# Scales of x ahead of the weights' scales, and one product by C moved from VectorE to GpSimd, in a Mamba and FP4-FFN kernel on 8 cores

## The chip, the cores and the metric

The kernel runs on all 8 cores of one Trainium2 chip. Each core handles 2 of the 16 sequences (512 tokens of 128 numbers) and has all weights; the cores don't talk to each other. The metric is the device time in microseconds (us) of the slowest core. The engines are TensorE (PE), VectorE (DVE), ScalarE (ACT), GpSimd (POOL) and SyncE (SP, which only issues DMAs here). Die 0 holds cores 0 to 3, die 1 holds cores 4 to 7.

## What is computed

A layer norm, then a Mamba block and an FP4-quantised FFN on the same normalised input, added to x:

```python
def mamba(x, ...):                                  # per sequence: 256 steps, 256 channels, 16 states
    x_in, z = split(x @ in_proj_w.T, 2)
    x_in = silu(causal_conv4(x_in) + conv_b)        # 4 taps, each channel by itself
    delta_in, B, C = split(x_in @ x_proj_w.T)
    delta = softplus(delta_in @ dt_proj_w.T + dt_proj_b)
    A = -exp(A_log)
    for t: h = exp(delta * A) * h + delta * B * x_in      # [256, 16]
           y = sum_over_states(h * C) + D * x_in
    return (y * silu(z)) @ out_proj_w.T

def q(x):                                           # blocks of 16 along the last axis
    scale = max(max|x| / 6, 1e-12)
    return round_to_fp4_grid(x / scale) * scale

def ffn(x):
    h = silu(q(x) @ q(w_gate).T) * (q(x) @ q(w_up).T)     # 128 -> 352
    return q(h) @ q(w_down).T

xn = layernorm(x)
out = x + mamba(xn) + ffn(xn)
```

## The kernel before

The work is written out by hand for each engine; every wait on a semaphore stands in the code, and each engine runs its instructions in the order of the text. Channels lie on the partitions, in two halves of 128; tokens lie along the free axis (512). A scan over the tokens is one VectorE instruction for one state of one half (`scan`, L564, instruction at L573), so there are 32 of them, in 8 groups of 4: group n is half n // 4 and states 4 (n mod 4) to 4 (n mod 4) + 3. Scan (n, j) needs exp(delta A) of its state from ScalarE (`expo`, L332, instruction at L345), written to a PSUM bank that becomes free when an earlier scan is done, and the input term `dbx` = u times B with u = delta x_in, made by VectorE for group 0 (L562) and by GpSimd in two instructions a group after that (`times_b`, L708, instruction at L718).

Before the scans:

- SP loads x, then `xp_nat`, `in_nat`, `conv_col`, the FFN weights and the small things (L277 to L291). All DMAs of SP stand in one queue.
- VectorE makes the layer norm (L473 to L492, the result is `xn`). TensorE transposes `in_nat` (`turn`, instruction at L789, into `y_ps`), then `xn` (L817), multiplies x_proj by dt_proj (`delta_weights`, L812) and multiplies the transposed `xn` by the input weights (`product`, instruction at L795). What is transposed is copied out of PSUM by ScalarE.
- The convolution of half 1 is done by VectorE: one scaling (L515) and three multiply-adds that each add to the one before (L520, `conv_x`, semaphore `conv_step`), from `misc_ps`. The convolution of half 0 is done by TensorE, with the taps folded into the weights (four products, L837, recorded at L795 as `misc_ps<-xnT,convT`). ScalarE applies silu to each (L391, L394), which gives `x_in`.
- From `x_in`, TensorE makes the rows of B and C (L843, `bcT`) and delta (L848, recorded at L795, `deltaT`). ScalarE makes `dt` with softplus, VectorE u (L547), and the scans start.
- The quantisation has an order of its own. For each quantised thing, VectorE takes the largest of each block of 16 (`largest`, L235) and makes the scale, its reciprocal and a slightly smaller reciprocal (`small_scale` L232, `small_rcp` L233, `small_shrink` L234; `scales`, L494, does all four in a row). GpSimd multiplies by the reciprocal (`by_rcp`, L236), VectorE rounds in three operations (`exponent` L237, `step_up` L240, `step_off` L241), GpSimd multiplies by the scale (`by_scale`, L243). `qx_scale` and `qx` belong to x, `ffn_scale` and `fp_quotients` to the FFN weights. The semaphore `qx_v` counts VectorE's steps on x, `qw_v` those on the weights, `qx_p` and `qw_p` GpSimd's.

While the scans run, TensorE transposes each group's states (`turn_states`, L743, instruction at L754), ScalarE copies them to `hT` (`move_turned`, L348, instruction at L352) and TensorE sums them with C (`sum_states`, L770, instruction at L777). The FFN runs in between; its output products are `out_ffn` (L894, instruction at L898), for token tiles 0 to 3.

The last group (n = 7) is summed in another way: its four states are multiplied by rows of C (`times_c`, L582, instruction at L589; the rows stand in `c_rows`, a part of `b_rows`). Rows 2 and 3 of C have silu(z) multiplied in by GpSimd first (L735, semaphore `c_gated`). Products 0 and 1 are added by GpSimd (L738, semaphore `added_p`), 2 and 3 by VectorE in two token halves (L670). TensorE joins y of half 1 from the sum and from the groups before (`join_y`, L916, instructions at L919 and L922); VectorE gates it (L673); the output products (`out_mamba`, L901, instruction at L903) take y of half 0 (`yg[:, 0]`), products 2 and 3 (`prod[:, 2]`) and y of half 1 (`yg[:, 1]`); VectorE adds the result to x (L676), and SP stores it.

These lines set the order at the end on VectorE and GpSimd:

```python
if n == 7 and j == 1:          # VectorE, behind scan (7, 1)
    times_c(0)
    times_c(1)
...
pool.wait_ge(multiplied, 2)    # GpSimd, behind the gating of C
pool.tensor_tensor(prod[:, 0, :], prod[:, 0, :], prod[:, 1, :], ALU.add).then_inc(added_p, 1)
```

## Time and profile before

| what | us |
|---|---|
| median of 3 runs | 88.09 (87.54 to 88.56) |
| the profiled execution, its own time | 88.25 |
| its span on the slowest core (core 0) | 86.5 |
| spans of the 8 cores | 83.8 to 86.5 |
| busy on core 0: PE, DVE, ACT, POOL | 72.4, 72.6, 57.6, 53.9 |

The profile is one execution, recorded by the hardware profiler on all cores; times in it count from the first instruction of the core. The page shows the slowest core, core 0; other cores were asked for where the prediction says so. An instruction's start is recorded when the engine takes it up, so its duration can hold a wait for something that isn't a semaphore, and neighbours on one engine overlap by some hundredths.

### The profile page before, as it was taken

How to read it: one execution, taken by the hardware profiler on the slowest of the kernel's cores; microseconds unless marked ns; L12 is line 12 of the kernel's file. 1: busy time of each engine (PE TensorE's matmuls, PEld its weight loads, DVE VectorE, ACT ScalarE, POOL GpSimd, SP SyncE). 2: the span in 40 equal slices, each digit the busy share in tenths (PEclk: the TensorE clock that was granted, in tenths of full speed). 3: DMA queues.
4: the chain of work that ended last, by engine and by line, in shares of the span. 5: the costliest groups of instructions: out<-in, count | busy, mean ns of one | idle time of the engine just before them, and what ended most of it. 6: DMA issues, size and time to landing. Idle time of an engine off the chain costs nothing.

```text
span 86.5 us, 1546 instructions; the slowest of 8 cores (83.8 to 86.5 us)
## 1 busy us (share of the span) xinstructions
PE 72.4 (84%) x587; PEld 49.2 (57%) x587; DVE 72.6 (84%) x105; ACT 57.6 (67%) x103; POOL 53.9 (62%) x35
## 2 busy tenths in 40 slices
PE   2993999729999899986299999499579999899970
PEld 2360855114333545674279585284469989797960
DVE  0068189999944999999999989999998999999950
ACT  5012779165539999998786979485569999876000
POOL 5700007240993699893398899997299999945000
PEclk9999999996599999999965999999999999999999
DMA  0978940000118789734995000085000000000004
GB/s 18 293 196 217 408 168 8 0 0 0 30 49 226 224 186 272 173 121 176 392 401 226 9 8 0 0 250 235 0 8 0 0 0 0 8 0 0 0 0 121
DMA packets 6258, 9.56 MB, mean 111 GB/s; under 512 B 1510, under 2 KB 4556, under 8 KB 6124
## 3 DMA queue, kind: packets, MB, share of 16 engines
q1 hardware_dynamic: 5980, 9.22, 33.2%
q10 hardware_dynamic: 272, 0.26, 0.9%
q8 instruction: 4, 0.07, 0.4%
q14 instruction: 2, 0.02, 0.1%
HBM read 8.07 MB, written 1.41 MB: 110 GB/s over the span
## 4 chain that ended last, share of the span: by engine, by line
PE 39%; DVE 28%; ACT 11%; issue 8%; DMA 7%; SPq 4%; ACTq 0%; DVEq 0%
DVE hs L573 11%; PE misc_ps L795 7%; PE turn_ps L754 7%; DMA fp_values<-in_L_ffn_w_down 7%; ACT hT L352 5%; PE y_ps L777 4%; ACT dA_ps L345 4%; PE y_ps L795 3%; PE turn_ps L795 3%; PE y_ps L843 3%; PE misc_ps L903 2%; DVE conv_x L520 2%; DVE dbx L562 2%; DVE fp_quotients L241 2%; PE misc_ps L783 2%
## 5 line engine op out<-in xcount | busy, mean ns | idle before, releaser
L718 POOL TENSOR_TENSOR dbx<-u,b_rows 128x1024 f32<-128x1024 f32 x14 | 33.0, 2388 | 5.1 <-DMA b_rows<-bc_rows_dram 5.1
L573 DVE TENSOR_TENSOR_SCAN hs<-dA_ps,dbx 128x512 f32<-128x512 f32 x30 | 35.2, 1208 | 0.5 <-ACT dA_ps L345 0.3
L345 ACT ACTIVATE dA_ps<-dt,A_col 128x510 f32<-128x510 f32 x30 | 20.7, 703 | 5.9 <-DVE hs L573 5.9
L754 PE MATMUL turn_ps<-ident,hs 128*128 128x128 f32 x112 | 16.8, 296 | 5.8 <-DVE hs L573 5.4
L754 PEld LDWEIGHTS turn_ps<-ident,hs 128*128 128x128 f32 x112 | 14.4, 197 | 8.8 <-DVE hs L573 6.9
L352 ACT COPY hT<-turn_ps 128x512 f32<-128x512 f32 x28 | 15.3, 600 | 1.6 <-PE turn_ps L754 1.3
L236 POOL TENSOR_TENSOR fp_quotients<-fp_values,ffn_scale 128x1120 f32<-128x1120 f32 x1 | 2.1, 2095 | 9.8 <-DVE ffn_scale L234 9.8
L777 PE MATMUL y_ps<-hT,c_diag 128*32 128x128 f32 x224 | 8.2, 294 | 0.0
L777 PEld LDWEIGHTS y_ps<-hT,c_diag 128*32 128x32 f32 x224 | 6.5, 145 | 0.8 <-issue 0.2
L243 POOL TENSOR_TENSOR fp_quotients<-fp_quotients,ffn_scale 128x384 f32<-128x384 f32 (+1 forms) x3 | 3.3, 1096 | 3.3 <-DVE fp_quotients L241 3.3
L801 PE MATMUL misc_ps<-ident 128*128 128x512 f32 x4 | 3.8, 1101 | 1.5 <-POOL ident L684 1.5
L474 DVE BATCH_NORM_STATS2 stats<-x_sb 128x6 f32<-128x128 f32 x4 | 0.9, 282 | 4.8 <-DMA x_sb<-in_L_attn_x 4.8
L843 PE MATMUL y_ps<-x_in,bcT 128*128 128x512 f32 x4 | 2.6, 780 | 2.1 <-ACT x_in L391 2.1
L243 POOL TENSOR_TENSOR fp_quotients<-fp_quotients,qh_scale 128x1408 f32<-128x1408 f32 x1 | 2.6, 2593 | 2.3 <-DVE fp_quotients L241 2.3
L783 PE MATMUL y_ps<-ident 128*128 128x512 f32 x8 | 3.8, 593 | 0.0
L795 PE MATMUL misc_ps<-xnT,convT 128*128 128x512 f32 x8 | 3.7, 604 | 0.0
L795 PE MATMUL misc_ps<-xnT,inT 128*128 128x512 f32 x6 | 3.1, 626 | 0.3 <-DVE dbx L562 0.3
L783 PE MATMUL misc_ps<-ident 128*128 128x512 f32 x6 | 3.2, 636 | 0.0
L236 POOL TENSOR_TENSOR fp_quotients<-fp_values,qh_scale 128x1408 f32<-128x1408 f32 x1 | 2.6, 2597 | 0.8 <-DVE hs L573 0.8
L235 DVE TENSOR_REDUCE ffn_scale<-fp_values 128x70 f32<-128x1120 f32 x1 | 1.3, 1321 | 2.0 <-DMA fp_values<-in_L_ffn_w_down 2.0
L898 PE MATMUL misc_ps<-downT,hqT 128*128 128x128 f32 (+1 forms) x24 | 3.0, 274 | 0.0
L795 PE MATMUL y_ps<-x_in,deltaT 128*128 128x512 f32 x4 | 3.0, 892 | 0.0
(149 smaller groups left out, 133.2 us busy)
## 6 DMA issues: line engine op xcount, KB each, us to landing
b_rows<-bc_rows_dram SPq DMA_DIRECT2D x10, 512.0 KB, 7.1
c_diag_dram<-c_diag SPq DMA_DIRECT2D x1, 1024.0 KB, 6.5
c_diag<-c_diag_dram SPq DMA_DIRECT2D x1, 768.0 KB, 13.5
x_sb<-in_L_attn_x SPq DMA_DIRECT2D x1, 256.0 KB, 4.1
dtw_nat<-in_L_attn_dt_proj_w ACTq DMA_DIRECT2D x1, 256.0 KB, 3.9
xp_nat<-in_L_attn_x_proj_w SPq DMA_DIRECT2D x1, 256.0 KB, 5.1
in_nat<-in_L_attn_in_proj_w SPq DMA_DIRECT2D x1, 256.0 KB, 6.9
c_diag<-c_diag_dram SPq DMA_DIRECT2D x1, 256.0 KB, 5.8
```

Of the source, the lines that this page charges most:

```text
L236: by_rcp = lambda eng, sc, src, q: eng.tensor_tensor(blk(q), blk(src), wide(sc, 2), ALU.mult)
L243: by_scale = lambda eng, sc, q: eng.tensor_tensor(blk(q), blk(q), wide(sc, 1), ALU.mult)
L345: act.activation(cols(dA_bank(m)[:, :]), cols(dt[:, half, :]), ACT.Exp, scale=A_col[:, half, s:s + 1]).then_inc(exp_done, 1)
L352: act.copy(hT[:, n % 2, 4 * q:4 * q + 4, :].rearrange("p o d -> p (o d)"), turn_ps[q % 2][:, :]).then_inc(hT_moved, 1)
L573: dve.tensor_tensor_scan(out=hs[n % 3][:, TOK * j:TOK * j + TOK], data0=dA_bank(m)[:, :], data1=dbx[n % 3][:, j, :], initial=0.0, op0=ALU. ...
L718: pool.tensor_tensor(dbx[n % 3][:, 2 * p:2 * p + 2, :], u[:, half, :].unsqueeze(1).broadcast_to([P, 2, TOK]), b_rows[:, SG * sg + 2 * p:SG ...
L754: last = pe.transpose(turn_ps[q % 2][:, o * P:o * P + P], cols[:, 4 * q + o, :], ident[:, :])
L777: last = pe.matmul(y, lhsT=by_off(c_diag[:, sg, :])[:, off, :], rhs=hT[:, n % 2, off, :], start=False, stop=(n in (NSG - 1, STEPS - 2) and ...
L783: last = pe.matmul(bank_in[:, :], lhsT=ident[:, :], rhs=ident[:, :].unsqueeze(1).broadcast_to([P, TILES, P]), start=True, stop=True)
L795: last = pe.matmul(ps, lhsT=l, rhs=r, start=(k == 0), stop=(k == len(lhs) - 1))
L801: pe.matmul(misc_ps[0][:, :], lhsT=ident[:, :], rhs=ident[:, :].unsqueeze(1).broadcast_to([P, TILES, P]), start=True, stop=True)
L843: last = pe.matmul(y_ps[0][:, :], lhsT=bcT[:, k, :, :].rearrange("p r m -> p (r m)"), rhs=x_in[:, k, :], start=(i == 0), stop=(i == 1))
```

## The change

- **VectorE**: all four steps of the scales of x stand right behind the layer norm, ahead of the scales of the FFN weights. Before, only the largest of each block stood there, and the other three stood between the multiply-adds of the convolution.
- **GpSimd**: the product of x by its reciprocal goes ahead of that of the weights.
- **SP**: `in_nat` is loaded ahead of `xp_nat`. TensorE gets a wait for `xp_nat` of its own.
- **The last group**: the product of state 0 by C moves from VectorE to GpSimd, behind the gating of C and ahead of GpSimd's sum; the counts that are waited for go down by one (`multiplied`) or up by one (`added_p`).
- **ScalarE**: in group 7 the last exponential goes ahead of two copies of the transposed states.
- **TensorE**: the FFN output of tile 2 moves to the end of group 5; tile 3 stays in group 6. The half-0 output products of tiles 2 and 3 go between the last two sums of states instead of behind `join_y`.

```diff
@@ SP
             sp.dma_start(x_sb[:, :, :], x_t).then_inc(x_loaded, 16)
+            sp.dma_start(in_nat[:, :, :], in_proj_w.rearrange("(c p) k -> p c k", p=P)).then_inc(in_in, 16)
             sp.dma_start(xp_nat[:, :, :], x_proj_w[0:DI, :].rearrange("(c p) k -> p c k", p=P)).then_inc(xp_in, 16)
-            sp.dma_start(in_nat[:, :, :], in_proj_w.rearrange("(c p) k -> p c k", p=P)).then_inc(in_in, 16)
@@ ScalarE
                 expo(n, 2)
                 if n == 5:
                     move_yT(0)
-                if n == 7:
-                    move_turned(n - 1, 2)
-                    move_turned(n - 1, 3)
                 expo(n, 3)
                 if n == 0:
                     silus()
-                elif n < 7:
+                else:
                     move_turned(n - 1, 2)
                     move_turned(n - 1, 3)
@@ VectorE
             dve.wait_ge(ln_step, 16)
-            largest(dve, *X_[0:2]).then_inc(qx_v, 1)
+            scales(qx_v, X_[0], X_[1])
             dve.wait_ge(ffn_in, 16 * 5)
             dve.wait_ge(pad_zeroed, 2)
             scales(qw_v, ffn_scale, W_[1])
...
             for k in range(1, TAPS):
-                dve.wait_ge(qx_v, k)
-                (small_scale, small_rcp, small_shrink)[k - 1](dve, qx_scale).then_inc(qx_v, 1)
                 dve.wait_ge(conv_step, k)
...
             def times_c(j):
 
-                if j == 0:
+                if j == 1:
                     dve.wait_ge(c_rows_loaded, 16 * PAIRS)
...
                     if n == 7 and j == 1:
 
-                        times_c(0)
                         times_c(1)
...
             times_c(2)
             times_c(3)
-            dve.wait_ge(multiplied, 4)
+            dve.wait_ge(multiplied, 3)
@@ GpSimd
+            pool.wait_ge(qx_v, 4)
+            by_rcp(pool, *X_[0:3]).then_inc(qx_p, 1)
             pool.wait_ge(qw_v, 4)
             by_rcp(pool, *W_[0:3]).then_inc(qw_p, 1)
-            pool.wait_ge(qx_v, 4)
-            by_rcp(pool, *X_[0:3]).then_inc(qx_p, 1)
...
-            pool.wait_ge(multiplied, 2)
+            pool.wait_ge(scan_done, SG * (STEPS - 1) + 1)
+            pool.tensor_tensor(prod[:, 0, :], hs[(STEPS - 1) % 3][:, 0:TOK], c_rows[:, 0, :], ALU.mult).then_inc(added_p, 1)
+            pool.wait_ge(added_p, 1)
+            pool.wait_ge(multiplied, 1)
             pool.tensor_tensor(prod[:, 0, :], prod[:, 0, :], prod[:, 1, :], ALU.add).then_inc(added_p, 1)
@@ TensorE
             pe.wait_ge(moved_dtw, 1)
+            pe.wait_ge(xp_in, 16)
             for kb, c in ((0, 0), (0, 1), (1, 0)):
                 delta_weights(kb, c)
...
-                pe.wait_ge(added_p, 1)
+                pe.wait_ge(added_p, 2)
                 pe.matmul(y_ps[0][:, :], lhsT=ident[:, :], rhs=prod[:, 0, :], start=True, stop=False, skip_group_check=True)
...
                 if n == 6:
-                    out_ffn((2, 3))
+                    out_ffn((3,))
...
                     out_mamba(yg[:, 0, :], woT[:, 0, :], (0, 1))
+                    out_ffn((2,))
 
             sum_states(STEPS - 3)
+            out_mamba(yg[:, 0, :], woT[:, 0, :], (2, 3))
             sum_states(STEPS - 2)
             join_y()
-            out_mamba(yg[:, 0, :], woT[:, 0, :], (2, 3))
 
             for b in range(SEQS):
-                pe.wait_ge(multiplied, b + 5)
+                pe.wait_ge(multiplied, b + 4)
                 out_mamba(prod[:, 2, :], woT[:, 1, :], (2 * b, 2 * b + 1))
```

How it moves the instructions, at three places. First VectorE, from the end of the layer norm to the end of its convolution; `qx_scale` holds the scales of x, `ffn_scale` those of the weights, `conv_x` the convolution of half 1. Before:

```order
L235 TENSOR_REDUCE qx_scale<-xn 128x32 [waits ln_step]
L235 TENSOR_REDUCE ffn_scale<-fp_values 128x70 [waits pad_zeroed,ffn_in]
L232 TENSOR_SCALAR ffn_scale<-ffn_scale 128x70 [waits qw_v]
L233 RECIPROCAL ffn_scale<-ffn_scale 128x70 [waits qw_v]
L234 TENSOR_SCALAR ffn_scale<-ffn_scale 128x70 [waits qw_v]
L515 TENSOR_SCALAR conv_x<-misc_ps,conv_col 128x512 [waits conv_in,made_x]
L232 TENSOR_SCALAR qx_scale<-qx_scale 128x32 [waits qx_v]
L520 SCALAR_TENSOR_TENSOR conv_x<-misc_ps,conv_col,conv_x 128x2x255 [waits conv_step]
L233 RECIPROCAL qx_scale<-qx_scale 128x32 [waits qx_v]
L520 SCALAR_TENSOR_TENSOR conv_x<-misc_ps,conv_col,conv_x 128x2x254 [waits conv_step]
L234 TENSOR_SCALAR qx_scale<-qx_scale 128x32 [waits qx_v]
L520 SCALAR_TENSOR_TENSOR conv_x<-misc_ps,conv_col,conv_x 128x2x253 [waits conv_step]
```

And now (line numbers are those of the changed kernel):

```order
L235 TENSOR_REDUCE qx_scale<-xn 128x32 [waits ln_step]
L232 TENSOR_SCALAR qx_scale<-qx_scale 128x32 [waits qx_v]
L233 RECIPROCAL qx_scale<-qx_scale 128x32 [waits qx_v]
L234 TENSOR_SCALAR qx_scale<-qx_scale 128x32 [waits qx_v]
L235 TENSOR_REDUCE ffn_scale<-fp_values 128x70 [waits pad_zeroed,ffn_in]
L232 TENSOR_SCALAR ffn_scale<-ffn_scale 128x70 [waits qw_v]
L233 RECIPROCAL ffn_scale<-ffn_scale 128x70 [waits qw_v]
L234 TENSOR_SCALAR ffn_scale<-ffn_scale 128x70 [waits qw_v]
L512 TENSOR_SCALAR conv_x<-misc_ps,conv_col 128x512 [waits conv_in,made_x]
L515 SCALAR_TENSOR_TENSOR conv_x<-misc_ps,conv_col,conv_x 128x2x255 [waits conv_step]
L515 SCALAR_TENSOR_TENSOR conv_x<-misc_ps,conv_col,conv_x 128x2x254 [waits conv_step]
L515 SCALAR_TENSOR_TENSOR conv_x<-misc_ps,conv_col,conv_x 128x2x253 [waits conv_step]
```

The three small operations on `qx_scale` have left the convolution for the place ahead of the weights.

Second, TensorE's end, from the last sums of states (`y_ps<-hT,c_diag`) to the last output products (`misc_ps<-woT`). Before:

```order
L777 MATMUL y_ps<-hT,c_diag 32x128 [waits hT_moved]
L777 MATMUL y_ps<-hT,c_diag 32x128 x15
L777 MATMUL y_ps<-hT,c_diag 32x128 [waits hT_moved]
L777 MATMUL y_ps<-hT,c_diag 32x128 x15
L919 MATMUL y_ps<-dbx,ident 128x512 [waits added_p]
L922 MATMUL y_ps<-ident,yT 128x4x32 [waits yT_moved]
L922 MATMUL y_ps<-ident,yT 128x4x32 x3
L903 MATMUL misc_ps<-woT,yg 128x128 x2
L903 MATMUL misc_ps<-woT,dbx 128x128 [waits multiplied]
```

And now:

```order
L774 MATMUL y_ps<-hT,c_diag 32x128 [waits hT_moved]
L774 MATMUL y_ps<-hT,c_diag 32x128 x15
L901 MATMUL misc_ps<-woT,yg 128x128 x2
L774 MATMUL y_ps<-hT,c_diag 32x128 [waits hT_moved]
L774 MATMUL y_ps<-hT,c_diag 32x128 x15
L917 MATMUL y_ps<-dbx,ident 128x512 [waits added_p]
L920 MATMUL y_ps<-ident,yT 128x4x32 [waits yT_moved]
L920 MATMUL y_ps<-ident,yT 128x4x32 x3
L901 MATMUL misc_ps<-woT,dbx 128x128 [waits multiplied]
```

Two products on y of half 0 have moved from behind the join to between the two sums.

Third, GpSimd's end, from its last input terms (`dbx<-u,b_rows`) on. Before:

```order
L243 TENSOR_TENSOR fp_quotients<-fp_quotients,qh_scale 128x1408 [waits qh_v]
L718 TENSOR_TENSOR dbx<-u,b_rows 128x1024 [waits scan_done] x4
L735 TENSOR_TENSOR b_rows<-b_rows,silu_z 128x1024 [waits c_rows_loaded,moved_z]
L738 TENSOR_TENSOR dbx<-dbx 128x512 [waits multiplied]
L63 UNCONDITIONAL_BRANCH
```

And now:

```order
L243 TENSOR_TENSOR fp_quotients<-fp_quotients,qh_scale 128x1408 [waits qh_v]
L712 TENSOR_TENSOR dbx<-u,b_rows 128x1024 [waits scan_done] x4
L729 TENSOR_TENSOR b_rows<-b_rows,silu_z 128x1024 [waits c_rows_loaded,moved_z]
L732 TENSOR_TENSOR dbx<-hs,b_rows 128x512 [waits scan_done]
L735 TENSOR_TENSOR dbx<-dbx 128x512 [waits multiplied,added_p]
L63 UNCONDITIONAL_BRANCH
```

One product (`dbx<-hs,b_rows`) stands between the gating of C and the sum.

## Rows read from the trace of the kernel before

**Rows 1.** Cores: span and mean granted TensorE clock.

```profile
core 0: 86.5 us, clock 0.961
...
core 4: 86.2 us, clock 0.960
core 5: 84.6 us, clock 1.000
```

**Rows 2.** Core 0, one stretch: length, busy time of each engine, clock, DMA.

```profile
27.18:84.12 56.94, 50.35 (x529) 38.70 (x525) 55.31 (x67) 44.41 (x78) 42.94 (x19) 0.97 0.32 107
```

**Rows 3.** Chain that ended last, core 0: start us, us, what.

```profile
14.16 1.56 DVE qx_scale L232
...
16.37 0.26 DVE qx_scale L233
...
17.20 0.09 DVE qx_scale L234
...
24.30 1.72 PE misc_ps L795 x4
```

**Rows 4.** Timeline, core 0, VectorE: start, us, instruction [idle before <-releaser].

```profile
11.09 1.32 DVE L235 TENSOR_REDUCE ffn_scale<-fp_values 128x70 f32<-128x1120 f32 x1 [2.03 <-DMA fp_values<-in_L_ffn_w_down]
...
14.08 1.64 DVE L232 TENSOR_SCALAR qx_scale<-qx_scale 128x32 f32<-128x32 f32 x1
...
17.23 0.74 DVE L520 SCALAR_TENSOR_TENSOR conv_x<-misc_ps,conv_col,conv_x 128x506 f32<-128x506 f32 x1
...
22.18 1.56 DVE L241 SCALAR_TENSOR_TENSOR fp_quotients<-fp_steps,fp_quotients 128x736 f32<-128x736 f32 x1
```

**Rows 5.** Timeline, core 0, GpSimd, before the scans.

```profile
13.59 2.10 POOL L236 TENSOR_TENSOR fp_quotients<-fp_values,ffn_scale 128x1120 f32<-128x1120 f32 x1 [9.79 <-DVE ffn_scale L234]
...
21.74 1.22 POOL L243 TENSOR_TENSOR fp_quotients<-fp_quotients,ffn_scale 128x384 f32<-128x384 f32 x1 [3.32 <-DVE fp_quotients L241]
22.92 1.74 POOL L243 TENSOR_TENSOR qx<-qx,qx_scale 128x512 f32<-128x512 f32 x1
```

**Rows 6.** Timeline, core 0, TensorE, before the scans.

```profile
8.70 0.55 PE L789 MATMUL y_ps<-ident,in_nat 128*128 128x128 f32 x3 [1.46 <-DMA in_nat<-in_L_attn_in_proj_w]
...
18.94 2.59 PE L843 MATMUL y_ps<-x_in,bcT 128*128 128x512 f32 x4 [2.12 <-ACT x_in L391]
```

**Rows 7.** Core 0, TensorE alone, one stretch: length, busy, granted clock, DMA.

```profile
19.00:23.00 4.00, 4.00 (x6) 0.64 0.00 1
```

**Rows 8.** Timeline, core 1, TensorE.

```profile
14.39 3.70 PE L795 MATMUL misc_ps<-xnT,convT 128*128 128x512 f32 x8
```

**Rows 9.** Timeline, core 5, TensorE.

```profile
15.48 3.70 PE L795 MATMUL misc_ps<-xnT,convT 128*128 128x512 f32 x8
19.20 1.96 PE L843 MATMUL y_ps<-x_in,bcT 128*128 128x512 f32 x4
...
22.71 1.88 PE L795 MATMUL misc_ps<-x_in,deltaT 128*128 128x512 f32 x4
```

**Rows 10.** Timeline, core 0, VectorE, behind scan (7,1).

```profile
76.09 0.92 DVE L589 TENSOR_TENSOR dbx<-hs,b_rows 128x512 f32<-128x512 f32 x1
```

**Rows 11.** Timeline, core 0, GpSimd, the end.

```profile
74.09 2.37 POOL L735 TENSOR_TENSOR b_rows<-b_rows,silu_z 128x1024 f32<-128x1024 f32 x1
77.70 1.30 POOL L738 TENSOR_TENSOR dbx<-dbx 128x512 f32<-128x512 f32 x1 [1.23 <-DVE dbx L589]
```

**Rows 12.** Timeline, core 0, TensorE, the end.

```profile
74.00 1.17 PE L754 MATMUL turn_ps<-ident,hs 128*128 128x128 f32 x8 [0.35 <-DVE hs L573]
75.00 1.50 PE L898 MATMUL misc_ps<-downT,hqT 128*128 128x128 f32 x12
...
79.23 1.13 PE L919 MATMUL y_ps<-dbx,ident 128*128 128x512 f32 x2
...
81.09 0.61 PE L903 MATMUL misc_ps<-woT,yg 128*128 128x128 f32 x4
...
82.60 1.06 PE L903 MATMUL misc_ps<-woT,yg 128*128 128x128 f32 x8
```

## The prediction, made blind

> **What bounds the kernel now.** I read the cores first, then the chain of waits, then the engines around each link of it, then other cores at the same place. The slowest are cores 0 and 4, both with a lower mean clock than core 5 [rows 1]. The profiled execution took 88.25 us, so 1.8 us (88.25 - 86.5) lie around its span, and it stands 0.16 above the 88.09 median.
>
> From the first input term of the scan (27.18) to the last output addition (84.12) VectorE is busy 55.31 of 56.94 us on core 0 [rows 2]. What other engines do in that stretch hardly moves the end; a gain has to bring this block forward, or take VectorE work out of it near its end.
>
> What sets the block's start is the convolution of half 1 on VectorE. The chain runs through it and charges three tiny operations on the scales of x, standing between the multiply-adds, with 1.56, 0.26 and 0.09 us [rows 3]. The first is only 32 columns wide and yet takes 1.64 (14.08 to 15.72), while GpSimd's product over the weights runs from 13.59 to 15.69: it ends 0.03 after GpSimd does [rows 4, 5]. So it waits for GpSimd, and the multiply-adds behind it wait too. Earlier, VectorE stood idle for 2.03 us until the last FFN weight landed [rows 4].
>
> TensorE then pays again on core 0. Its convolution of half 0 ends at 16.82 (18.94 less 2.12 of idling), it waits for x_in, and after that idling its granted clock is 0.64 on average over 19 to 23 us, a mixture of its two levels, 2.4 and 1.2 GHz [rows 6, 7]. The products from 18.94 to 26.02 take 7.08 us there [rows 3, 6]; the same on core 5, from 19.20 to 24.59, take 5.39 [rows 9]. The drop costs 1.69 us.
>
> **Part 1, the scales of x ahead of the weights' scales; the weights' wait for GpSimd behind the scales of x.** On core 0 the three operations fall into the 2.03 us of idling. The same three operations on the weights' 70 columns are over by 13.59, when GpSimd starts, at most 1.18 after their reduction (11.09 + 1.32 [rows 4, 5]); on 32 columns I estimate 0.8. That fits, so the weights' scales start no later. Of the 1.91 us on the chain I keep 1.6: each multiply-add depends on the one before, and without a small operation between them about 0.1 us of each hand-over becomes visible, three times. Bounds are 1.4 and 1.91. The convolution then ends at 17.97 - 1.6 = 16.4 (17.97 being the last multiply-add's 17.23 + 0.74 [rows 4]), before TensorE's 16.82, and x_in comes about 1.5 us earlier. What is late next is TensorE's own convolution, with an idle time behind it of some 0.5 us in place of 2.12. So I take the clock's drop to be gone on cores 0 and 4: 86.5 - 1.5 - 1.7 = 83.3 for core 0.
>
> Not every core gets this. On core 5 TensorE's convolution runs from 15.48 to 19.18, and the products follow at 19.20 [rows 9]: VectorE is no longer what they wait for, and the gain there is nothing. On core 1 it ends at 18.09 [rows 8], which leaves 1.1 us less to wait for than on core 5. On such a core the three operations go ahead of the weights' scales without an idle time to cover them; that puts the weights' scales back by some 0.8 us, but takes more out of the convolution behind them, so VectorE's half still ends before TensorE's. Core 5 therefore becomes the slowest, with the 84.6 us it has.
>
> GpSimd's quotient of x moves ahead of that of the weights. It fits into the time before the weights' scales are made, and no longer holds up the first exponent operation on VectorE. I count this at nothing, since the rounding chain ends well before the scan's input term is due.
>
> **Part 2, the weight loads.** in_nat takes the second place on SP's queue, xp_nat the third. Now in_nat lands at 8.70 and TensorE has waited 1.46 us for it [rows 6]. On core 0 the swap lets TensorE start sooner by up to 0.6 us, but half 0 also waits for ScalarE, so I count nothing; the cost is bounded by 0 and -0.6 there, and on the late cores it is nothing, since the load is not what they wait for. The added wait for xp_nat stands in front of three weight products, with the product for half 1 queued behind. xp_nat should land about where in_nat lands now, while those products follow the four transposes of xn: hidden. If it were late by 1 us, half 1's input would be, and VectorE's convolution on core 0 would lose what is left of that.
>
> **Part 3, the end.** VectorE now makes two products by C after scan (7,1). The first takes 0.92 (76.09 to 77.01), as GpSimd's gating of C runs until 74.09 + 2.37 = 76.46 [rows 10, 11]: 0.55 of work behind a wait. With one product left, scan (7,2) starts some 0.6 earlier, and with the last exponential ahead of two copies (7,3) can follow at once. The copies it passes come hardly later, since TensorE's transposes are what they wait for.
>
> GpSimd gets that product and then its sum. Its sum of the same width took 1.30 [rows 11]. If VectorE's remaining product goes first (to 77.01), GpSimd ends at 77.01 + 1.25 + 1.30 = 79.56 instead of 79.00. So TensorE's join, which starts at 79.23 now [rows 12], starts at 79.6: 0.37 later. The two half-0 output products no longer stand behind it at 81.09; they go between the two sums of states, where the wait for GpSimd covers them. The next products, which now start at 81.61 behind VectorE's additions, follow the join at 81.09 + 0.37 = 81.46, as VectorE is earlier by then; they take 0.99, and the last ones run from 82.45 instead of 82.60 [rows 12]. I take -0.15 for the end. Bounds: -0.5 (GpSimd no later than now; 81.09 in place of 81.61) and +0.95 (the first rival).
>
> The FFN output tile that moves into group five (half of a 1.50 us row) fills a gap of 0.35 before the next transposes and delays them by up to 0.4; the same time is saved after them [rows 12]. What waits for them are two copies and, behind these, exponential (7,2), which its scan needs only two scans later. Nothing.
>
> Who goes first is read from the front: VectorE's 736-column rounding was issued at 22.18 while GpSimd worked from 21.74 to 22.96, and ended at 23.74, 0.78 after; GpSimd's next operation, issued at 22.92, took 1.74 and ended 0.92 after VectorE [rows 4, 5]. The one that waited longer went first, and at the end VectorE is that one.
>
> The Trainium skill ("SBUF — State Buffer", Who interferes with whom) describes this as an exclusive hold on a shared port pair, for a whole instruction, by whichever issues first. By that rule a product on GpSimd that is issued first blocks VectorE's product fully; rows 4 and 5 agree that the waiting engine gets nothing until the other ends.
>
> **Sum.** Core 5: 84.6 - 0 - 0.15 = 84.45; core 0: 83.3 - 0.15 = 83.15. Slowest 84.45 + 1.8 = 86.25 against 88.25, and against the median 86.25 - 0.16 = **86.1 us**.
>
> **Rivals.**
> GpSimd's product gets in ahead of VectorE's. Then VectorE waits until 76.5 + 1.25 = 77.75, its product ends at 78.3 and the last two scans come 0.7 later than now, ahead of two more products and the additions: +0.95 at the end. For it: the two are issued within 0.4 us. Against it: VectorE's stands waiting from 76.17. 84.6 + 0.95 + 1.8 - 0.16 = 87.2.
> The late cores are less late. Core 5's TensorE convolution ends 1.1 us after core 1's [rows 8, 9]; with loads as on core 1, the slowest is 84.6 - 1.1 - 0.15 = 83.35, or 85.0 us. For it: of the three cores shown there only core 5 is so late. Against it: the end is set by the last of eight.
> The stall stays: the multiply-adds themselves wait for GpSimd's product. Then core 0 keeps its idle time and its clock: 86.5 - 0.15 + 1.8 - 0.16 = 88.0. Against it: the third multiply-add took 0.74 [rows 4] with GpSimd at work.
> TensorE's clock falls on the core that now ends last. One drop before the scans costs 1.69, so 86.1 + 1.7 = 87.8; a second, on the convolution of half 0, makes 89.5, slower than before. It turns slower once the drops cost more than the 2.0 us gained. For it: this clock falls on core 0 after 2.12 us of idling. Against it: core 5 leaves TensorE no idle time there.
>
> **Chances.** Forecast 0.57, GpSimd first 0.1, less late cores 0.19, stall stays 0.05, one drop 0.05, two drops 0.04. About 1% (0.9 us) can be told from no change. Faster by more than that, below 87.2: 0.56 + 0.05 + 0.19 = 0.80; within: 0.16; slower: 0.04. The range goes from 84.7 (the less late cores with -0.5 at the end) to 87.5 (GpSimd first, and a little).
>
> **What would show it.** The weights' scales on core 0 still start when the last weight lands, the three small operations stand before them, and the multiply-adds follow one another within 0.8 us. TensorE's idle time after its convolution is under 1 us, with the granted clock at 2.4 GHz from 19 to 23 us on all cores. The slowest core is one whose products follow its TensorE convolution at once. At the end VectorE's product ends before GpSimd's. A slowest core that still idles 2 us before the products, or VectorE's product ending behind GpSimd's, makes the prediction wrong.

## The result, and the profile after

The changed kernel took 86.51 us (median of 8 runs, 85.59 to 87.55), the kernel before 87.98 on the same chip; the ratio is 0.986, with a 95% interval of 0.981 to 0.991. (The ratios leave out executions that took over 1.5% more than the kernel's fastest or had one die late at a lower clock; the medians hold all of them.) The same file on another chip gave 85.72 against 87.23, ratio 0.989 (0.983 to 0.995). The forecast was 86.1, so the time is near it. The gain is smaller than was said: 1.5 us by the medians of either chip, 1.0 to 1.2 by the ratios, where 1.99 was forecast. The profiled execution took 85.59, 1.8 of it outside its span of 83.8; core 4 is the slowest.

Spans and clocks of the cores, answering to [rows 1]:

```profile
core 0: 83.7 us, clock 0.980
...
core 4: 83.8 us, clock 0.980
core 5: 82.2 us, clock 1.000
core 6: 83.8 us, clock 0.980
```

In this execution no core has 0.96, and five of the eight end between 83.6 and 83.8. The next lines show core 4: the scan stretch from the first input term to the last addition, and TensorE's clock where core 0 had lost it (stretch, length, busy time with instructions of PE, PEld, DVE, ACT, POOL, then clock, DMA share, GB/s; answers to [rows 2, 7]):

```profile
27.91:81.61 53.70, 47.48 (x516) 37.22 (x514) 51.75 (x59) 41.19 (x73) 43.33 (x20) 0.97 0.31 99
19.00:23.00 4.00, 4.00 (x10) 1.71 (x9) 3.40 (x8) 2.85 (x5) 2.38 (x2) 1.00 0.07 16
```

VectorE still fills the scan stretch. The clock from 19 to 23 us is full, 2.4 GHz, here and on the other seven cores; before it was 0.64 on core 0 [rows 7] and 0.57 on core 4. The chain that ended last has changed where it starts (start us, us, what; answers to [rows 3]):

```profile
0.75 6.12 DMA x_sb<-in_L_attn_x
...
10.43 0.70 DVE qx_scale L235
...
11.15 0.19 DVE qx_scale L232
...
11.84 1.32 DVE ffn_scale L235
...
14.94 0.76 DVE conv_x L515
...
18.21 1.96 PE y_ps L841 x4
```

It now begins with the load of x, goes through the scales of x and of the weights, and on through VectorE's convolution. Before, core 0's chain hung on the FFN weights, which land later than an early x. Core 4, VectorE (start, us, instruction, idle before and its releaser; answers to [rows 4]):

```profile
10.43 0.69 DVE L235 TENSOR_REDUCE qx_scale<-xn 128x32 f32<-128x512 f32 x1
11.15 0.18 DVE L232 TENSOR_SCALAR qx_scale<-qx_scale 128x32 f32<-128x32 f32 x1
11.36 0.35 DVE L233 RECIPROCAL qx_scale<-qx_scale 128x32 f32<-128x32 f32 x1
11.75 0.18 DVE L234 TENSOR_SCALAR qx_scale<-qx_scale 128x32 f32<-128x32 f32 x1
11.84 1.31 DVE L235 TENSOR_REDUCE ffn_scale<-fp_values 128x70 f32<-128x1120 f32 x1
...
14.16 0.74 DVE L512 TENSOR_SCALAR conv_x<-misc_ps,conv_col 128x512 f32<-128x512 f32 x1
14.94 2.31 DVE L515 SCALAR_TENSOR_TENSOR conv_x<-misc_ps,conv_col,conv_x 128x510 f32<-128x510 f32 x3
```

The operation that took 1.64 takes 0.18, the three together 0.78 (11.15 to 11.93). The convolution runs from 14.16 to 17.25, 3.09 where it was 4.57 on core 0 (13.41 to 17.98), and 3.09 on every core. The weights' maxima follow the scales of x at once: with x at 6.9 us no idle time covers these. On core 2, whose x came at 5.0, VectorE still idles 1.48 us behind the scales of x until the last weight lands, as the prediction had it for an early core. GpSimd (answers to [rows 5]) multiplies by the scales of x before the weights' scales are there:

```profile
12.02 1.06 POOL L236 TENSOR_TENSOR qx<-xn,qx_scale 128x512 f32<-128x512 f32 x1 [8.23 <-DVE qx_scale L234]
14.32 2.10 POOL L236 TENSOR_TENSOR fp_quotients<-fp_values,ffn_scale 128x1120 f32<-128x1120 f32 x1 [1.25 <-DVE ffn_scale L234]
```

TensorE of core 4 (answers to [rows 6, 8, 9]):

```profile
6.76 1.11 PE L786 MATMUL turn_ps<-ident,dtw_nat 128*128 128x128 f32 x4 [1.46 <-DMA dtw_nat<-in_L_attn_dt_proj_w]
...
14.27 3.70 PE L792 MATMUL misc_ps<-xnT,convT 128*128 128x512 f32 x8
18.21 1.96 PE L841 MATMUL y_ps<-x_in,bcT 128*128 128x512 f32 x4 [0.24 <-ACT x_in L391]
```

Its wait for x_in is 0.24 us here and 0.24 to 0.96 over the cores; before it was 0.88 to 2.12 on seven cores and nothing on core 5. At the end, on core 4, VectorE, then GpSimd, then TensorE (answers to [rows 10 to 12]):

```profile
70.31 3.42 DVE L568 TENSOR_TENSOR_SCAN hs<-dA_ps,dbx 128x512 f32<-128x512 f32 x3
73.84 0.73 DVE L584 TENSOR_TENSOR dbx<-hs,b_rows 128x512 f32<-128x512 f32 x1
74.50 2.32 DVE L568 TENSOR_TENSOR_SCAN hs<-dA_ps,dbx 128x512 f32<-128x512 f32 x2
...
80.56 0.87 DVE L670 TENSOR_TENSOR x_sb<-misc_ps,x_sb 128x256 f32<-128x256 f32 x2 [0.58 <-PE misc_ps L901]
```

```profile
71.65 2.38 POOL L729 TENSOR_TENSOR b_rows<-b_rows,silu_z 128x1024 f32<-128x1024 f32 x1
73.98 1.74 POOL L732 TENSOR_TENSOR dbx<-hs,b_rows 128x512 f32<-128x512 f32 x1
75.81 1.31 POOL L735 TENSOR_TENSOR dbx<-dbx 128x512 f32<-128x512 f32 x1
```

```profile
77.17 1.13 PE L917 MATMUL y_ps<-dbx,ident 128*128 128x512 f32 x2
...
79.02 1.06 PE L901 MATMUL misc_ps<-woT,dbx 128*128 128x128 f32 x8
```

VectorE's product ends at 74.57, GpSimd's at 75.72. Scan (7,1) ends at 73.73 and the last addition at 81.43: 7.70 us, where core 0 had 7.95 before (76.17 to 84.12).

### The profile page after: what moved, and what is told of

It reads as the page before. It is cut to its first block, busy times and chain, and to the rows that moved or that the text cites. A ratio compares the mean times of both kernels' runs of the same rounds, so it can differ in the third digit from the quotient of the medians.

```text
span 83.8 us, 1548 instructions; the slowest of 8 cores (82.2 to 83.8 us)
## 1 busy us (share of the span) xinstructions
PE 71.9 (86%) x587; PEld 49.2 (59%) x587; DVE 70.8 (85%) x104; ACT 57.4 (69%) x103; POOL 55.8 (67%) x36
## 3 DMA queue, kind: packets, MB, share of 16 engines
HBM read 8.07 MB, written 1.41 MB: 113 GB/s over the span
## 4 chain that ended last, share of the span: by engine, by line
PE 30%; DVE 28%; POOL 16%; issue 10%; DMA 7%; ACT 3%; POOLq 2%; ACTq 0%; DVEq 0%
POOL dbx L712 11%; DVE hs L568 8%; PE misc_ps L792 8%; DMA x_sb<-in_L_attn_x 7%; PE turn_ps L751 4%; PE turn_ps L792 3%; POOL b_rows L729 3%; DVE conv_x L515 3%; PE y_ps L841 2%; DVE dbx L557 2%; PE y_ps L774 2%; DVE fp_quotients L241 2%; PE misc_ps L780 2%; PE y_ps L792 2%; DVE fp_quotients L240 2%
## 5 line engine op out<-in xcount | busy, mean ns | idle before, releaser
L243 POOL TENSOR_TENSOR fp_quotients<-fp_quotients,ffn_scale 128x384 f32<-128x384 f32 (+1 forms) x3 | 4.1, 1374 | 4.2 <-DVE fp_quotients L241 4.2
L236 POOL TENSOR_TENSOR qx<-xn,qx_scale 128x512 f32<-128x512 f32 x1 | 1.1, 1057 | 8.2 <-DVE qx_scale L234 8.2
L798 PE MATMUL misc_ps<-ident 128*128 128x512 f32 x4 | 3.8, 1100 | 1.5 <-POOL ident L678 1.5
L780 PE MATMUL misc_ps<-ident 128*128 128x512 f32 x6 | 3.8, 749 | 0.0
L896 PEld LDWEIGHTS misc_ps<-downT,hqT 128*128 128x128 f32 (+1 forms) x24 | 2.9, 192 | 0.0
```

What stands on the lines that cost most here:

```text
L236: by_rcp = lambda eng, sc, src, q: eng.tensor_tensor(blk(q), blk(src), wide(sc, 2), ALU.mult)
L243: by_scale = lambda eng, sc, q: eng.tensor_tensor(blk(q), blk(q), wide(sc, 1), ALU.mult)
L780: last = pe.matmul(bank_in[:, :], lhsT=ident[:, :], rhs=ident[:, :].unsqueeze(1).broadcast_to([P, TILES, P]), start=True, stop=True)
L798: pe.matmul(misc_ps[0][:, :], lhsT=ident[:, :], rhs=ident[:, :].unsqueeze(1).broadcast_to([P, TILES, P]), start=True, stop=True)
L896: pe.matmul(out_bank(t), lhsT=hqT[0:w, c, tok[t]], rhs=downT[0:w, c, :], start=(t % 2 == 0 and c == 0), stop=False, skip_group_check=True)
```

## The experiments

Twelve runs were made, the last of them of the changed kernel once more. Each was timed against the kernel before in turns on one chip, whose median is given; "end" is the time from the end of scan (7,1) to that of the last addition.

**e1_front**: the kernel before with the scales of x ahead, and GpSimd's two products exchanged.

```diff
-            largest(dve, *X_[0:2]).then_inc(qx_v, 1)
+            scales(qx_v, X_[0], X_[1])
...
-                dve.wait_ge(qx_v, k)
-                (small_scale, small_rcp, small_shrink)[k - 1](dve, qx_scale).then_inc(qx_v, 1)
```

> The kernel before with the first part alone: all scales of x ahead of the weights' scales, and GpSimd's quotient of x first. Loads, end and TensorE as before. My theory: this part makes nearly all of the gain. On VectorE the convolution, from the start of its scaling to the end of its third multiply-add, goes from 4.57 us to 3.1 on a core where it took 4.57; the products behind it run at the full granted clock on all cores (19 to 23 us); the end (scan (7,1) to the last addition) stays at 7.95. Time about 1.2 us under the kernel before. Rival (the gain is made at the end, or by the loads): the convolution gets shorter, but the time stays within 0.4 us of before.

Measured: 86.55 against 87.23, ratio 0.995 (0.991 to 0.999). The convolution takes 3.10 us on all cores, the clock from 19 to 23 us is full on all, and the end is still 7.95. The part does to each core what it was to do, and the kernel gains half a per cent: in the profiled execution the last core is core 2 (84.7), whose x came at 7.6 us and whose TensorE convolution ended at 18.48.

**e2_pool_order**: the kernel before with GpSimd's products exchanged and nothing else; the small operations stay in the convolution.

```diff
-            pool.wait_ge(qw_v, 4)
-            by_rcp(pool, *W_[0:3]).then_inc(qw_p, 1)
             pool.wait_ge(qx_v, 4)
             by_rcp(pool, *X_[0:3]).then_inc(qx_p, 1)
+            pool.wait_ge(qw_v, 4)
+            by_rcp(pool, *W_[0:3]).then_inc(qw_p, 1)
```

> The kernel before with GpSimd's order alone: its quotient of x goes ahead of that of the weights; the three small operations stay between VectorE's multiply-adds. GpSimd then has nothing to do while the first of them runs. My theory (the first small operation waits until GpSimd's product ends): it takes 0.2 us instead of 1.64, and the convolution 3.6 to 3.9 us instead of 4.57. GpSimd's quotient of the weights starts 3 us later than before, so the rounding on VectorE ends later and may take back the gain at u. Rival (it waits for the multiply-add or for PSUM, not for GpSimd): it still takes over 1.4 us.

Measured: 88.5, ratio 1.019 (1.008 to 1.029): slower. Core 3, VectorE, then GpSimd:

```profile
14.82 0.75 DVE L515 TENSOR_SCALAR conv_x<-misc_ps,conv_col 128x512 f32<-128x512 f32 x1 [0.60 <-PE misc_ps L795]
15.48 0.17 DVE L232 TENSOR_SCALAR qx_scale<-qx_scale 128x32 f32<-128x32 f32 x1
...
17.21 0.74 DVE L520 SCALAR_TENSOR_TENSOR conv_x<-misc_ps,conv_col,conv_x 128x506 f32<-128x506 f32 x1
20.50 0.74 DVE L237 TENSOR_SCALAR fp_steps<-fp_quotients 128x1120 int32<-128x1120 int32 x1 [2.54 <-POOL fp_quotients L236]
...
25.90 1.52 DVE L547 TENSOR_TENSOR u<-dt,x_in 128x512 f32<-128x512 f32 x1
```

```profile
17.35 1.06 POOL L236 TENSOR_TENSOR qx<-xn,qx_scale 128x512 f32<-128x512 f32 x1 [13.56 <-DVE qx_scale L234]
18.36 2.10 POOL L236 TENSOR_TENSOR fp_quotients<-fp_values,ffn_scale 128x1120 f32<-128x1120 f32 x1
```

The three operations stand where they stood, yet the first takes 0.17 and the convolution 3.13 (14.82 to 17.95), because GpSimd is idle. So nearly all of the 1.47 us was GpSimd's hold, as the prediction read [rows 4, 5], and not the operations. The Trainium skill ("SBUF — State Buffer", Who interferes with whom) says that `tensor_scalar` can enter a mode that needs the port pair VectorE shares with GpSimd, and is then fully blocked while GpSimd holds it, and that an operation with at most one input from SBUF, outside such modes, is not. 1.64 against 0.17 us for the same `tensor_scalar` agrees with the first, and the multiply-adds, which read PSUM and one SBUF tensor and took 0.74 with GpSimd at work, agree with the second. The price is on the other side: GpSimd's weights wait until 18.36, the rounding waits for them, and u starts 6.47 us after TensorE's first product (19.43), where in the changed kernel 4.43 pass (18.21 to 22.64). Making the scales of x first is needed so that GpSimd's product for x is out of the way before the weights' begins.

**e3_end**: the changed kernel with front and loads as before, so only the end is changed. 

> The changed kernel with the first part and the loads put back: only the end is changed (GpSimd's product by C, last exponential ahead of the copies, tile 2 of the FFN output in group five, half-0 output products between the sums). My theory: scan (7,1) to the last addition takes 7.65 to 7.8 instead of 7.95; time 0.2 us under the kernel before. Rival (the end makes the gain): 0.8 us or more.

Measured: 87.39 against 87.23, ratio 0.998 (0.992 to 1.004): not to be told from no change. The end is 7.7 us on seven cores, and the convolution 4.57. Core 6, which waited 1.92 us for x_in, is the last with 86.1; TensorE alone:

```profile
19.00:23.00 4.00, 4.00 (x6) 0.60 0.00 0
```

On core 2 the end takes 8.60. There GpSimd's product went ahead of VectorE's, with nothing to make it do so (VectorE, then GpSimd):

```profile
74.49 2.04 DVE L586 TENSOR_TENSOR dbx<-hs,b_rows 128x512 f32<-128x512 f32 x1
74.67 1.31 POOL L734 TENSOR_TENSOR dbx<-hs,b_rows 128x512 f32<-128x512 f32 x1
```

This is the prediction's first rival. VectorE's product was issued 0.18 us before GpSimd's, as on other cores, and yet ended after it.

**e4_loads_back**: the changed kernel with the loads of xp_nat and in_nat in the old order. 

> The changed kernel with the loads in their old order (xp_nat, then in_nat; TensorE's wait for xp_nat stays). My theory: no difference to the changed kernel beyond 0.3 us, since the last core is not one that waits for in_nat. Rival (the swap makes part of the gain): 0.5 us or more over the changed kernel, with TensorE's convolution of half 0 ending over 0.5 us later on cores where x comes early.

Measured: 85.79, ratio 0.985 (0.978 to 0.992), like the changed kernel: in the time the swap is worth nothing that shows. The profiled execution was the longest of five (87.80), and shows what a late core can cost. Core 1 ends at 86.0, with x at 7.5 us. TensorE, and its clock in three stretches:

```profile
7.33 0.66 PE L786 MATMUL turn_ps<-ident,dtw_nat 128*128 128x128 f32 x4 [2.03 <-DMA dtw_nat<-in_L_attn_dt_proj_w]
...
11.31 2.77 PE L809 MATMUL dA_ps<-dtwT,xp_nat 128*128 128x256 f32 x6
...
16.85 3.70 PE L792 MATMUL misc_ps<-xnT,convT 128*128 128x512 f32 x8
```

```profile
5.40:8.70 3.30, 1.37 (x6) 1.00 0.88 228
8.80:15.50 6.70, 6.18 (x16) 0.50 0.54 203
15.70:20.50 4.80, 4.80 (x19) 1.00 0.00 0
```

After its warm-up TensorE waits 2.03 us for a weight, then works, and its clock stands at 1.2 GHz from 8.8 to 15.5 us. The convolution of half 0 ends at 20.55, where on core 2 of e1_front, with x at 7.6, it ended at 18.48. The products follow without a pause: none of what VectorE saved counts there.

**e5_gpsimd_first**: the changed kernel, with VectorE's product by C made to wait for GpSimd's (the first rival).

```diff
+                    dve.wait_ge(added_p, 1)
                 if j == 2:
                     dve.wait_ge(c_gated, 1)
```

> The changed kernel with VectorE's product by C waiting for GpSimd's: the first rival of the prediction, forced. My theory: GpSimd's product takes 1.25 to 1.30 then (1.74 in the changed kernel, of which the rest is a wait for VectorE's), VectorE's ends 1.3 us after scan (7,1) more than now, scan (7,2) starts 1.2 to 1.4 later, and the stretch from scan (7,1) to the last addition grows from 7.7 to 8.8 to 9.1. Rival (the two products go side by side, and the rest of the 1.74 is GpSimd's own time): GpSimd's product still takes about 1.7.

Measured: 86.71 against 87.46, ratio 0.993 (0.989 to 0.997). Core 4, VectorE, then GpSimd:

```profile
73.31 0.69 DVE L585 TENSOR_TENSOR dbx<-hs,b_rows 128x512 f32<-128x512 f32 x1 [1.64 <-POOL dbx L733]
73.92 2.33 DVE L568 TENSOR_TENSOR_SCAN hs<-dA_ps,dbx 128x512 f32<-128x512 f32 x2
```

```profile
71.92 1.30 POOL L733 TENSOR_TENSOR dbx<-hs,b_rows 128x512 f32<-128x512 f32 x1
```

GpSimd's product takes 1.30 when VectorE waits; so of the 1.74 in the changed kernel 0.44 were its own wait for VectorE. The same section of the Trainium skill says that a VectorE instruction with two inputs from SBUF, as this product has, contends with a GpSimd instruction that reads SBUF; these times agree. The end is 8.80, so it matters by 1.10 us who goes first, and against the end before (7.95) this order costs 0.85, where the rival said 0.95.

**e6_product_back**: the changed kernel with both products by C on VectorE again. 

> The changed kernel with the product of state 0 by C back on VectorE; all else as changed. My theory: this product is the smaller part of the gain at the end, since GpSimd's sum is what TensorE's join waits for in both: scan (7,1) to the last addition takes 7.7 to 7.8, against 7.71 in the changed kernel. Rival (moving the product is what makes the end shorter): 7.9 or more.

Measured: 86.14, ratio 0.985 (0.976 to 0.994). The end is 7.91 to 7.95 on every core, 7.67 to 7.72 in the changed kernel: moving the product is worth some 0.22 of the 0.25 us, and what else was moved at the end almost nothing. The expectation had that the other way round. The ratio, that of the changed kernel, is too coarse to show it.

**e8_after_warm3** and **e9_before_warm3**: WARM_UP 3 instead of 2, so that TensorE stays busy until a late weight lands, in the changed kernel and in the one before. 

> The changed kernel with one warm-up product more on TensorE (3 instead of 2, 1.9 us of work at the low clock, on the identity, its result unused). What is open: why the changed kernel gained 1.5 us and not 2.0. My theory: the core that ends last is now one on which x lands late (near 7 us) and on which TensorE idles from 5.3 us until its first weights land, so that its granted clock rises only at 10 to 13 us or falls again, and its convolution of half 0 ends at 18.5 to 20.5; on such a core the change gains next to nothing. With the idle time filled, the clock is up by 8 us on every core, the convolution of half 0 ends by 18.2 on every core, and the time is 0.5 to 1.2 us under the changed kernel's 86.5. Rival (the late landing of x alone sets that core's end): the convolution of half 0 still ends after 18.5 somewhere, and the time is within 0.3 us of the changed kernel, or more, as cores with early loads start their first transposes 1 to 2 us later.

> The kernel before with the same additional warm-up product. My theory: the late cores gain here too, but cores with early loads still idle 2 us before the products and lose the clock at 20 us in some runs, so the time goes down by less than 0.5 us; the step from this kernel to the changed one with the same product is then larger than the 1.5 us measured, 1.7 to 2.3. Rival: it gains as much as in the changed kernel, and the step between the two stays at 1.5 or under.

Measured on one chip (before 87.46): the changed kernel with three 85.52, ratio 0.979 (0.974 to 0.984); the one before with three 87.96, ratio 1.000 (0.993 to 1.006). With three, TensorE's convolution of half 0 ends by 17.85 on every core of the changed kernel and by 18.17 in the one before. There the earlier end buys nothing, as VectorE's half still ends near 18 (waits of 1.1 to 2.0 us for x_in remain). Between these two kernels the change is worth 2.1% (0.9793 / 0.9999), or 1.8 us, and 2.4 by the medians: about the gain that was forecast.

**e10_before_busy**: the kernel before with `keep_warm(y_ps[0])` between TensorE's convolution and the products. 

> The kernel before with two idle products of TensorE (512 columns each) put between its convolution of half 0 and the products for B and C. Theory (the dip of TensorE's granted clock near 20 us follows its wait of about 2 us for x_in): the wait falls to 0.9 us or less on every core that had it, no core shows a clock under 2.4 GHz from 19 to 23 us, the products behind take 5.4 instead of 7.1 us on the cores that had the dip; the late cores, on which TensorE never waits there, get the two products (some 0.9 us) on top. As the last core is a late one, the time is the same as before or up to 1 us longer: ratio 1.000 to 1.010. Rival (the dip costs the whole kernel its 1.7 us): ratio 0.980 to 0.985. Other rival (the dip comes whether TensorE waits or not): the clock still falls near 20 us on some core.

Measured: 87.66 against 87.69, ratio 1.001 (0.994 to 1.007). Core 0, the inserted products, and the clock of TensorE alone:

```profile
18.30 1.88 PE L783 MATMUL y_ps<-ident 128*128 128x512 f32 x4
20.01 1.88 PE L844 MATMUL y_ps<-x_in,bcT 128*128 128x512 f32 x4
```

```profile
19.00:23.00 4.00, 4.00 (x10) 1.00 0.00 0
```

The two products are four instructions and take 1.71 us (18.30 to 20.01), twice what the expectation said; core 0, where TensorE would hardly have waited for x_in, pays 1.55 of it (18.46 to 20.01). The clock is full from 19 to 23 us on all eight cores. That is one execution, and the same holds for the one of e9_before_warm3, where TensorE had waits of up to 2.03 us there and no work in them; so it is in keeping with the drop coming from the wait, but does not show it. Nor is the kernel faster, and core 0, the last with 85.7, has a mean clock of 0.96 all the same. It lost its clock earlier, after a wait for in_nat (TensorE, then its clock):

```profile
8.82 0.55 PE L789 MATMUL y_ps<-ident,in_nat 128*128 128x128 f32 x3 [1.91 <-DMA in_nat<-in_L_attn_in_proj_w]
```

```profile
9.00:12.00 3.00, 3.00 (x12) 0.54 1.00 388
```

Its convolution of half 0 ended at 18.46 for that, where core 0 of the profile before had 16.82. Over all ten executions 9 of 80 cores have a mean clock under 0.97, against 12 of 104 for the kernel before on that chip: the products made such cores no rarer.

**e11_after_warm4**: four warm-up products in the changed kernel. 

> The changed kernel with four warm-up products of TensorE instead of two. Theory (on the last core the wait for x costs TensorE its clock, and three products cover that wait already): like three products, 85.5 us, ratio to the kernel before 0.977 to 0.984, the granted clock at 2.4 GHz by 7.8 us on every core. Rival (the latest cores, whose x lands last, still lose clock with three): four give 0.4 us more, ratio 0.972 to 0.976. Other rival (the fourth product stands in front of the transposes of the weights on the cores whose x lands early, and what is gained on the late cores is lost there): ratio 0.985 to 0.990.

Measured: 85.65 against 87.69, ratio 0.980 (0.973 to 0.988), no different from three. Nor is it from two: e12_expo_back, next, has two and 85.39 on the same chip.

**e12_expo_back**: the changed kernel with the last exponential behind the two copies again. 

> The changed kernel with the last exponential (7,3) back behind the two copies of turned states of group six. Theory (VectorE reaches scan (7,3) 2.0 us after scan (7,1) now, one product and one scan, and ScalarE's copies end about 1.2 us after that point): scan (7,3) waits some 0.3 to 0.6 us for its exponential, and the stretch from scan (7,1) to the last addition is 7.7 to 7.9 us, with GpSimd's sum and TensorE's join where they are; ratio to the kernel before 0.985 to 0.990, not to be told from the changed kernel. Rival (scan (7,3) is what the end hangs on): all of that wait shows at the end, 8.1 to 8.3 us. Other rival (no wait at all): 7.70 us, and scan (7,3) where it is.

Measured: 85.39 against 87.69, ratio 0.978 (0.970 to 0.985); the end is 7.70 on core 4. VectorE there:

```profile
73.47 2.37 DVE L571 TENSOR_TENSOR_SCAN hs<-dA_ps,dbx 128x512 f32<-128x512 f32 x2
```

Both last scans run with no wait between them (2.37 against 2.32), so the second rival holds: this edit is worth nothing, and the wait that was expected isn't there.

**e13_after_again**: the changed kernel once more. 

> The changed kernel once more, without an edit, on another chip and in more rounds. What is open: the changed kernel came at 0.986 of before, two kernels that differ from it by an edit of no effect (weight loads back, last exponential back) at 0.985 and 0.978, the one with three warm-up products at 0.979. Theory (in the changed kernel a core with a late x can lose TensorE's clock ahead of its convolution of half 0, and is then the last): ratio 0.984 to 0.988, and some runs have a slowest core of 84.5 us or more. Rival (the first measurement was a draw with late loads, and the changed kernel, the two kernels without effect and the one with three products are all the same): ratio 0.977 to 0.982, no run with a slowest core above 84.3 us, and then the third warm-up product is worth nothing.

Measured: 85.72 against 87.23, ratio 0.989 (0.983 to 0.995), just above the theory's 0.984 to 0.988. One of six executions has a slowest core of 84.5 us, at clock 0.96; the others 83.5 to 84.3. The rival's ratio of 0.977 to 0.982 lies just outside the interval. What the third warm-up product is worth stays open: 85.52 and 85.65 with three and four, 85.72 and 85.39 (e12_expo_back) with two.

## Why the prediction came near, and where it missed

**VectorE's convolution: right, a little less.** The small operation waited for GpSimd (e2_pool_order), and 1.47 us went where 1.6 were forecast, within the bounds of 1.4 and 1.91. The multiply-adds follow every 0.78 us, as was said.

**TensorE's clock on cores 0 and 4: right for the profile, mis-sized as a gain.** No core of the profiled execution loses it near 20 us any more. In the kept traces every core with a mean clock under 0.97 had lost it once before the scans: cores 0 and 4 of before and core 6 of e3_end near 20 us, core 5 of e1_front, core 1 of e4_loads_back and core 0 of e10_before_busy between 8 and 16. (A mean of 0.98 goes with a fall near 45 us that most cores have in either kernel.) In the 66 executions of before that were timed beside the experiments, 68 of 528 cores have it; with a third warm-up product (e9_before_warm3) still 14 of 96, and with that and the change (e8_after_warm3) none of 48. In e13_after_again 1 of 48 has it. Only the first measurement of the changed kernel differs: 15 of 64, all on die 1, among them the last core in five of its eight executions. None of these five left a trace, so why is open.

The term that was mis-sized is the 1.7 of "86.5 - 1.5 - 1.7". It counts the drop as if the last core always had it. In the 66 executions the slowest core's span is 85.7 us on average, and that core has a mean clock under 0.97 in 39; in the other 27 the 1.7 us were not to be had, and not every one of the 39 need have lost its clock near 20 us. I take this for one reason of the smaller gain; it is counted, and no run separates it. On the first chip it can't be the main one: the kernel before had 87.98 there, near the 88.09 of the forecast, and what is missing is the changed kernel's 86.51 for 86.1.

**"Core 5 gains nothing and becomes the slowest": half right.** The last core is one with a late x, but in the profiled execution none was as late as core 5 [rows 9]. Core 4, with its convolution of half 0 at 17.97, stands where core 1 stood [rows 8], and ended 0.9 us earlier (84.7 to 83.8): 0.75 from the earlier products (18.96 to 18.21) and some of the 0.25 at the end. That is near the rival of the less late cores, which gave 83.35. In other executions the last core is later (83.8 to 85.8 over the eight of the first measurement). So that the time came near 86.1 is partly luck: the 84.45 for the last core was taken from one late x in one execution.

**"VectorE's half still ends before TensorE's" on the late cores: wrong in effect.** VectorE ends at 17.25 and TensorE at 17.97 on core 4, but ScalarE makes x_in of half 1 first (to 18.07), and TensorE's products begin with it. They still wait 0.24 us there, and 0.46 to 0.65 on the other cores whose x came after 6.4 us. On these the scales of x have no idle time to hide in, or too little; on core 4 they put the weights' scales back by 0.8 us (1.41 from one reduction's start to the next, 0.60 on core 1 before), over half of what they saved in the convolution.

**The loads: right in the time**, nothing that shows (e4_loads_back). But the swap does more than was counted: TensorE's wait for in_nat, 1.38 to 1.90 us on the four early cores of before, is gone on the four earliest of the changed kernel, and after such a wait core 0 of e10_before_busy lost its clock. Whether the change makes such losses rarer is not shown.

**The end: right in order but for one core, and near in size.** VectorE's product went first and GpSimd's after it, 0.25 us saved for 0.15. So it is on 55 of the 56 cores in the seven profiles with these two products unforced; on core 2 of e3_end GpSimd went first, at 0.9 us. So the prediction's rule that the one which waited longer goes first is not a sure one, and the first rival can come true on a single core; what decides it is open. e6_product_back shows that it is the product moved to GpSimd that counts, e12_expo_back that the exponential does not, and e5_gpsimd_first prices the other order at 1.10 us. By itself the end is worth 0.2% (e3_end), the front 0.5% (e1_front), both together 1.1 to 1.4%. e1_front and e4_loads_back, timed on one chip, differ by the end and TensorE's wait for xp_nat; they are 0.76 us apart, and the end accounts for 0.25 (7.95 to 7.70). Their intervals just overlap, so the rest may be chance; that the parts add up to the whole is not shown.

**What stays open** is how often the last core loses its clock before the convolution of half 0, what the swap of the loads does to that, and so what more warm-up is worth. The cause of the clock's fall near 20 us, TensorE's wait for x_in, is argued: it goes with the wait, and shortening the wait made it rare, but waits of the same length also left the clock alone.

## What to carry to other kernels

With eight cores the gain is what the last core gains, and the last core is another in each execution: read from several which one it is, before a stall that the profile shows on two cores is counted in full. Where a tiny VectorE operation takes as long as a GpSimd instruction beside it, move GpSimd's work or the tiny operation, but follow what then comes late on GpSimd: the order alone cost 1.9%. When one product goes to GpSimd, see that the one VectorE needs next is issued first, and look at all cores, as on one of 56 it went second all the same. A mean clock says that a core lost its clock, not where: ask for it by stretches before a stall is blamed.

## What was not expected of the hardware

An idle time of some 2 us in the first 8 us had two different ends. On core 1 of e4_loads_back TensorE waited 2.03 us, and its clock stood at 1.2 GHz from 8.8 to 15.5; on core 2 of e13_after_again it waited 1.68 and the clock was full from 5.6 us on. The wait for x_in could end either way too: before, core 3 waited 1.86 us and kept its clock, core 4 waited 1.97 and lost it; in e3_end core 6 lost it after 1.92, while cores 1 and 3 kept it after 2.06 and 2.19.
